# One gathered bank shared with VectorE, and the norms of four tiles per half computed earlier

**Profile.** One profiled execution on the slowest core, in us unless ns is written; L12 is line 12 of the kernel. 1 busy time (PEld: TensorE's weight loads), 2 busy tenths in 40 slices (PEclk: granted clock), 3 DMA queues, 4 the chain that ended last, 5 costly groups with the idle time before them and its releaser, 6 DMA issues. The chain is left out here.

```text
span 1460.0 us, 72310 instructions; the slowest of 8 cores (1445.7 to 1460.0 us)
## 1 busy us (share of the span) xinstructions
PE 1176.9 (81%) x31168; PEld 768.4 (53%) x31168; DVE 959.4 (66%) x1325; ACT 814.2 (56%) x1187; POOL 686.8 (47%) x566
## 2 busy tenths in 40 slices
PE   1578888888888988888888888885577879777788
PEld 0355565555555555555555555553444466543665
DVE  2266776676767777667765666765667467873776
ACT  0155555555555555555555555563339866489775
POOL 3176666766667666676666766676201000011000
PEclk9789999999999999999999999996558789888999
DMA  9812222222222222222222222113124285741958
GB/s 155 145 39 43 45 46 53 47 43 45 46 53 47 45 47 46 52 46 49 45 45 45 50 43 42 27 30 74 30 73 152 77 273 157 235 153 42 279 144 241
DMA packets 75173, 122.35 MB, mean 84 GB/s; under 512 B 13408, under 2 KB 38000, under 8 KB 74864
## 3 DMA queue, kind: packets, MB, share of 16 engines
q1 hardware_dynamic: 48128, 92.30, 21.1%
q0 software_dynamic: 26736, 25.44, 13.2%
HBM read 117.93 MB, written 41.94 MB: 110 GB/s over the span
## 5 line engine op out<-in xcount | busy, mean ns | idle before, releaser
L807 DVE CAST W<-psW 128x1024 bf16<-128x1024 f32 x160 | 195.1, 1219 | 100.5 <-PE psW L602 98.5
L403 ACT CAST B<-psX 128x1024 bf16<-128x1024 f32 x128 | 129.8, 1014 | 87.4 <-PE psX L570 87.4
L803 DVE TENSOR_TENSOR AI<-A,eye 128x1024 bf16<-128x1024 bf16 x160 | 118.5, 757 | 44.2 <-ACT A L399 43.1
L1058 POOL TENSOR_TENSOR psel<-permT_sb,gmask_sb 128x256 bf16<-128x256 bf16 x32 | 19.8, 620 | 269.3 <-DVE permT_sb L1287 244.1
L519 PE MATMUL psD<-xnf,wq_sb 128*128 128x128 bf16 x2048 | 132.7, 224 | 14.3 <-DMA wq_sb<-wqT 7.9
L486 PE MATMUL psD<-wk_sb,xnf 128*128 128x512 bf16 x512 | 128.8, 397 | 18.3 <-DMA wk_sb<-wkT 13.1
L399 ACT CAST A<-psX 128x1024 bf16<-128x1024 f32 x128 | 130.2, 1017 | 19.0 <-PE psX L570 18.8
L495 PE MATMUL psD<-wv_sb,xnf 128*128 128x512 bf16 x512 | 128.8, 385 | 13.0 <-DMA wv_sb<-wvT 11.7
L545 PE MATMUL psD<-wo_sb,o_fm 128*128 128x512 bf16 x512 | 131.9, 393 | 1.3 <-issue 1.0
L519 PEld LDWEIGHTS psD<-xnf,wq_sb 128*128 128x128 bf16 x2048 | 120.5, 100 | 19.0 <-issue 16.2
L358 POOL TENSOR_TENSOR Ms_sb<-M_sb,b 128x1024 bf16<-128x1024 bf16 x31 | 68.7, 2215 | 128.8 <-DVE M_sb L851 128.8
(11 more groups left out here) (136 smaller groups left out, 2594.5 us busy)
## 6 DMA issues: line engine op xcount, KB each, us to landing
ring<-f1d SPq DMA_DIRECT2D x64, 256.0 KB, 4.0
ring<-f2d SPq DMA_DIRECT2D x64, 256.0 KB, 5.5
out<-ring SPq DMA_DIRECT2D x64, 256.0 KB, 4.0
xy<-x SPq DMA_DIRECT2D x68, 128.0 KB, 2.4
f1d<-f1w POOLq DMA_DIRECT2D x128, 64.0 KB, 2.5
f2d<-f2w POOLq DMA_DIRECT2D x128, 64.0 KB, 2.7
x1d<-x1b SPq DMA_DIRECT2D x64, 128.0 KB, 1.8
xy<-x1d SPq DMA_DIRECT2D x32, 256.0 KB, 3.1
```

Of the source, the lines that this page charges most:

```text
L403: s.copy(B[k][:], psX[:, 0:1024]).then_inc(s_b, 1)
L803: v.tensor_tensor(heads(AI[k][:, :]), heads(A[k][:, :]), by_mask(eye2), ALU.add).then_inc(s_ai, 1)
L807: v.tensor_copy((Wf if k == 5 else W[k % 2])[:], psW[:, 0:1024]).then_inc(s_w, 1)
```

**Old kernel.**

| | before |
|---|---|
| time, median of 3 | 1457.8 us (1455.39 to 1459.32) |
| profiled execution | 1463.14 us |
| its span, slowest core | 1460.0 us (cores 1445.7 to 1460.0) |
| PE busy | 1176.9 us (81%) |
| DVE busy | 959.4 us (66%) |
| ACT busy | 814.2 us (56%) |
| POOL busy | 686.8 us (47%) |

**Reference program.**

```python
def _L0_ffn_ref(x, controller, f1, f2, bias):
    grouped = x.reshape(x.shape[:-2] + (-1, 16, d))            # groups of 16 tokens
    logits = jnp.einsum('...btd,des->...btes', grouped, controller) + tie
    perm = (logits == jnp.max(logits, axis=-3, keepdims=True)).astype(x.dtype)
    sel = jnp.einsum('...btd,...btes->...besd', grouped, perm)   # one token per expert slot
    inner = jax.nn.relu(jnp.einsum('...besd,desf->...besf', sel, f1) + bias)
    inter = jnp.einsum('...besf,esfd->...besd', inner, f2)
    out = jnp.einsum('...besd,...btes->...btd', inter, perm)
    return out.reshape(x.shape)

x = L0_attn_x                                                    # (16, 2048, 1024)
x = x + _L0_attn_ref(_layernorm(x), Wq, Wk, Wv, Wo, alpha, beta) # chunks of 64, 16 heads
x = x + _L0_ffn_ref(_layernorm(x), controller, f1, f2, bias)
```

**Change tried.** The last gather step (q = 3) of a tile is copied by two engines: ScalarE takes half h = 0, VectorE half h = 1. Tiles 0 to 3 of each half are normed before the gather stage: those of the first half in the last two steps of attention, those of the second half between the expert pairs 16 to 28 of the first half, where their loads now lie as well. Within a gather stage statistics, logarithm and norm are left for tiles 4 to 15.

```diff
+NPRE = 4
@@ attention, act
                 if i >= NT + 1:
-                    choice_ln(s, env, i - NT - 1)
+                    choice_ln(s, env, 2 * (i - NT - 1))
+                    choice_ln(s, env, 2 * (i - NT - 1) + 1)
@@ attention, dve
                 if i == NT + 2:
-                    choice_stats(v, env, 1)
+                    choice_norm(v, env, 0)
+                    choice_norm(v, env, 1)
...
+                if i == NT + 2:
+                    choice_stats(v, env, 2)
+                    choice_stats(v, env, 3)
                 if ends:
                     x1_half(e, 0)
...
                 if i == NT + 1:
                     choice_stats(v, env, 0)
+                    choice_stats(v, env, 1)
                 if i == NT + 2:
-                    choice_norm(v, env, 0)
+                    choice_norm(v, env, 2)
+                    choice_norm(v, env, 3)
@@ phase B
+        def gathered_ps(q):
+            return P[q % 2][:, 0:1024].rearrange("p (h cb r) -> p h cb r", h=2, cb=4)
@@ sync
                 for p in range(NR, 32):
                     load_pair(32 * half + p)
+                    if half == 0 and 16 <= p < 16 + NPRE:
+                        load_y(p)
...
-                    if half == 0 and 2 <= tl < 2 + NY:
-                        load_y(16 + tl - 2)
+                    if half == 0 and 2 <= tl < 2 + NY - NPRE:
+                        load_y(16 + NPRE + tl - 2)
@@ act
             def gathered(n, q):
                 s.wait_ge(s_pg, 4 * n + q + 1)
-                s.copy(gather_place(n, q),
-                       P[q % 2][:, 0:1024].rearrange("p (h cb r) -> p h cb r", h=2, cb=4)).then_inc(s_ga, 1)
+                h = 1 if q == 3 else 2
+                s.copy(gather_place(n, q)[:, 0:h, :, :], gathered_ps(q)[:, 0:h, :, :]).then_inc(s_ga, 1)
...
-                    if j + 4 < 16:
+                    if NPRE <= j + 4 < 16:
                         choice_ln(s, env, n + 4)
...
+                    if half == 0 and 17 <= p < 17 + 3 * NPRE and p % 3 == 2:
+                        choice_ln(s, env, 16 + (p - 17) // 3)
...
-                    if half == 0 and tl in (9, 11):
-                        choice_ln(s, env, 16 + (tl - 9) // 2)
@@ pe
                 if 4 * n + q > 1:
                     t.wait_ge(s_ga, 4 * n + q - 1)
+                if n > 0 and q == 1:
+                    t.wait_ge(s_gv, n)
@@ dve
-                for j in range(-2, 17):
+                for j in range(-2, 18):
                     n = 16 * half + j
-                    if j + 3 < 16:
+                    if NPRE <= j + 3 < 16:
                         choice_norm(v, env, n + 3)
...
-                    if j + 4 < 16:
+                    if NPRE <= j + 4 < 16:
                         choice_stats(v, env, n + 4)
...
+                    if 0 <= j - 2:
+                        v.wait_ge(s_pg, 4 * (n - 2) + 4)
+                        v.tensor_copy(gather_place(n - 2, 3)[:, 1, :, :], gathered_ps(3)[:, 1, :, :]).then_inc(s_gv, 1)
...
+                    if half == 0 and 16 <= p < 16 + 3 * NPRE and p % 3 == 1:
+                        choice_stats(v, env, 16 + (p - 16) // 3)
+                    if half == 0 and 18 <= p < 18 + 3 * NPRE and p % 3 == 0:
+                        choice_norm(v, env, 16 + (p - 18) // 3)
...
-                    if half == 0 and tl in (8, 10):
-
-                        choice_stats(v, env, 16 + (tl - 8) // 2)
-                    if half == 0 and tl == 13:
-                        choice_norm(v, env, 16)
```

More of the change, by code:

```diff
@@ L934, in phase_b @@
     s_ga = sem("b_ga")
+    s_gv = sem("b_gv")
     s_w = [sem(f"b_w{r}") for r in range(NR)]
@@ L1232, in pe @@
                 t.wait_ge(s_ga, 4 * 16 * (half + 1))
+                t.wait_ge(s_gv, 16 * (half + 1))
                 t.wait_ge(s_pselT, 16 * (half + 1))
```

**Effect.** About level: a run takes 0.44% less time than it did.

The changed kernel takes 1449.5 us (median of 20 runs, 1446.1 to 1468.7) against 1456.5 us for the kernel before on the same chips: ratio 0.9956, 95% interval 0.9942 to 0.997, so 6.4 us faster (4.4 to 8.4). 1453.8 us with a range of 1446 to 1460 had been forecast, "-4" from the 1457.8 us of three runs. The longest of the 20 is an execution in which one die ran at a lower clock (0.89 to 0.90, elsewhere 0.93), and the ratio leaves it out.

The account below looks back on a forecast made before the run. It took ScalarE, then VectorE, to bound the steady gather, DMA and VectorE to fill the expert stage, and PE to bound the rows stage. -7 + 1.5 + 1.5 - 3.5 + 4 - 0.5 = -4 gave 1453.8 us, range 1446 to 1460.

Parts of the forecast that it names:

- the rest of the gather stages: Both gather stages after their starts: steady part +1.5 us and tail -3.5 us, together -2 us.
- Start of a gather stage: First transpose of y to first gather matmul: 14.05 us falls to 10.5, so -3.5 us per half, -7 in all.
- One pair of statistics in attention's last chain: End of attention: one pair of statistics, about 1.5 us, enters the last serial VectorE-TensorE chain, +1.5 us.
- Steady gather at full clock: Half bank's 0.6 us on VectorE fills its 0.41 us wait; VectorE becomes the bound, +0.2 per tile, +1.5 us.
- Tail of a gather stage: Six tiles at four ScalarE evictions lose half of one, partly given back: -0.3 us each, -3.5 over both halves.
- where the clock is low: Gather loop at 1.2 GHz runs through bank 2 and TensorE, so no gain there.
- First expert stage: Four y loads (1 MB, 3.7 us) and 8.2 us of VectorE work enter; half overlaps idle time, +4 us.
- Rows stage: Rows stage after the first half's experts, taken as PE-bound, gives back 0.5 us.
- The strongest case against: Expert stage pays loads and VectorE work in turn (+8 to +10), starts gain 2 us a half: 1463 us; slower 0.12.

**Why the prediction was right, point by point.**

The change made the kernel 6.4 us faster (ratio 0.9956, 0.9942 to 0.997), and two causes stand behind it: half of the last gathered bank copied by VectorE instead of ScalarE (alone: ratio 0.996, phase B, which is all behind attention, 5.4 us shorter) and the norms of four tiles per half done ahead (alone: ratio 0.9972, phase B 5.0 us shorter, less 2.0 us at the end of attention). Each alone is clear of noise by its time; what the norms add to the bank is read from the stages of single profiles, 4.4 us less 2.0.

The forecast of -4 us had the right sign and the right mechanisms but for one. Its range of 1446 to 1460 us held the time. By stages it was, for the starts of the two gather stages, the end of attention, the rest of the gather stages, the first expert stage and the rows stage, -7, +1.5, -2, +4 and -0.5 us; measured were -8.7, +2.0, -2.9, +2.8 and -1.8. All but the end of attention were forecast on the cautious side, so the terms didn't cancel by luck, and the sum came out too small.

- **Start of a gather stage, forecast -3.5 us a half.** Right, and larger: 13.8 to 9.2 us and 13.9 to 9.8, so -8.7 and not -7. The reason given, that only eviction, maximum and comparison would be left between TensorE's pieces, holds but for one pair of statistics (tile 4's), for which TensorE still waits 1.18 us. The forecast left out TensorE's clock, which explains little of it. In the first half it was 0.50 to 0.58 over this stretch and is 0.66 to 0.80 now; but in the kernel with the first half's norms ahead alone four cores had 0.54 to 0.56 and took 9.5 us, so some 0.3 us of the 4.6 are the clock's. In the second half the changed kernel takes 9.1 us on cores at 1.00 and 10.3 at 0.60, the kernel before 13.9 us at anything from 0.56 to 0.66, so some 0.5 us of the 4.1. A function table load of ScalarE (1.28 us) also stood inside this stretch before, where VectorE waited 2.12 us for the norm behind it and TensorE 2.67 us for the next y; now it stands at the end of it, and its wait falls behind the first gather matmul. About 0.6 to 0.9 us a half is given back behind the first gather matmul (70.9 to 71.8 us and 67.4 to 68.0 us with the norms ahead alone). In the first half this is seen: the norm of tile 4 waits 1.40 us for ScalarE, which loads that table first, and the fifth turn starts 1.5 us behind the first gather matmul, 0.5 us in the kernel before (means over the cores). The Trainium skill, page "ScalarE: Activation LUTs", section "What ACT_TABLE_LOAD costs", gives 1283 ns for the load, which is what the trace shows, and for a switch to another set of functions 1380 ns of drain on top, which this trace doesn't show (whether this load switches sets isn't known): the next activation starts 1.29 us after the load does, and the load started 0.13 us after the statistics it waited for.
- **One pair of statistics in attention's last chain, forecast +1.5 us.** Right in kind: from attention's last half of x1 to the product that follows it on VectorE 2.11 became 3.81 us, +1.7, and the whole way to the first turn +2.0.
- **Steady gather at full clock, forecast +1.5 us because VectorE becomes the bound.** This step failed. VectorE did become the bound, but at 4.08 us a tile, below the 4.13 of before. The forecast took the 0.41 us wait ahead of the norm for all the slack there was. Counted from start to start there was more. From VectorE's copy of pselT to the norm 0.68 us passed; in the changed kernel the instruction behind that copy starts 0.20 us after it, so 0.48 us could be filled, not 0.41, since instructions that follow each other without a wait overlap. A second wait of 0.15 us, with no mark of its own in the timeline, stood behind the norm: from norm to yf (VectorE's copy of the turned tile) 0.60 us passed, 0.45 now. yf reads the turn, and began 0.11 us after the turn's end; the turn had been held up behind a gather matmul that waited 0.52 us for ScalarE. 0.48 + 0.15 = 0.63 us is a little more than the 0.60 us that a half bank takes on VectorE to the next start, hence 4.08 instead of 4.13. In the changed kernel the turn is over 0.66 us before yf begins. Over five steady tiles the bank alone gained 0.4 us in the first half and nothing in the second, and added to the norms ahead 0.4 us in each, where the forecast had +1.5 over both. Timeline of the kernel before (core 0), then of the changed one (core 7):

```profile
1106.33 0.27 DVE L1290 COPY pselT_sb<-P 128x256 bf16<-128x256 bf16 x1
...
1106.56 0.40 PE L1148 MATMUL P<-psel,xy 64*128 64x256 bf16 x4 [0.52 <-ACT R L1070]
...
1106.88 0.62 PE L1115 MATMUL P<-ident_bf,xy 128*128 128x128 bf16 x8
...
1107.01 0.55 DVE L136 TENSOR_SCALAR xy<-xy,mv_y,rstd_y 128x1024 bf16<-128x1024 bf16 x1 [0.41 <-ACT rstd_y L130]
...
1107.61 0.69 DVE L1271 COPY yf<-P 128x1024 bf16<-128x1024 bf16 x1
```

```profile
1100.57 0.62 PE L1129 MATMUL P<-ident_bf,xy 128*128 128x128 bf16 x8
...
1100.60 0.27 DVE L1307 COPY pselT_sb<-P 128x256 bf16<-128x256 bf16 x1
1100.80 0.67 DVE L1311 CAST R<-P 128x512 bf16<-128x512 f32 x1
...
1101.40 0.53 DVE L137 TENSOR_SCALAR xy<-xy,mv_y,rstd_y 128x1024 bf16<-128x1024 bf16 x1
...
1101.85 0.68 DVE L1288 COPY yf<-P 128x1024 bf16<-128x1024 bf16 x1
```

- **Tail of a gather stage, forecast -3.5 us over both halves.** Right, in kind and in sum: where VectorE has no more statistics the intervals of the last five tiles sum to 16.95 us with the bank alone and to 19.44 before in the first half, and to 17.68 and 18.52 in the second, 3.3 us together. It isn't the even 0.3 us a tile of the forecast: 0.5 in the first half, 0.2 in the second. Why the halves differ isn't shown. With the rest of the gather stages, where the clock is low and no gain was expected, the bank alone gives 3.3 us in the first half and 1.8 in the second.
- **First expert stage, forecast +4 us from 1 MB of loads and 8.2 us of VectorE work.** Right: +2.8 with the change and +3.7 with the norms alone. Issuing the loads earlier, when DMA is idle, took 2.0 us off the stage, to 57.7; the kernels that have neither loads nor statistics there take 56.9, 55.9 and 56.1 us, so VectorE's work costs about 1.4 us. Both figures are good to about 1 us, which is how far the stage scatters between kernels with the same code in it. That 8.2 us of work cost so little fits an engine that waits while the weights come in: in the kernel before VectorE was busy 5.09 of 10 us in the middle of the stage, at DMA 93% busy.
- **Rows stage, forecast -0.5 us since it is PE-bound.** Too small: 53.3 became 51.5 us, and 53.3 us again with the second half's norms put back into it. The stage is PE-bound only while VectorE copies and adds. In the kernel before, the statistics of tiles 16 and 17 stand ahead of an eviction there, and the scatter matmul waits 0.83 us for it; TensorE is idle for 1.65 us of 10 in that stretch. Afterwards there is no such stretch: TensorE has 9.91 to 10.00 us in each 10 from 10 to 50 us into the stage. Window and timeline of before (core 0), then a window of after (core 7):

```profile
1240.00:1250.00 10.00, 8.35 (x106) 5.38 (x104) 8.93 (x16) 6.63 (x9) 0.00 (x0) 1.00 0.92 295
```

```profile
1239.92 0.69 DVE L117 BATCH_NORM_STATS2 bst_y<-xy 128x6 f32<-128x512 bf16 x1
...
1241.43 1.26 DVE L1303 COPY ring<-P 128x1024 bf16<-128x1024 bf16 x2
1242.45 0.62 PE L1202 MATMUL P<-ring,pselT_sb 128*64 128x512 bf16 x4 [0.83 <-DVE ring L1303]
```

```profile
1231.00:1241.00 10.00, 9.91 (x133) 6.78 (x131) 7.26 (x10) 6.60 (x7) 0.00 (x0) 1.00 0.93 291
```

The strongest case against (the first expert stage pays 8 to 10 us and the starts gain only 2 us a half) did not come about in either part.

For the second half alone the norms ahead are near break-even as they stand: without them phase B takes 378.7 us and with them 379.2. What they save in the start (3.8 us) and in the rows stage (1.8) is spent mostly in the expert stage (3.6), some 2 us of it on loads in a stretch where DMA is full. With those loads issued before the experts phase B takes 376.6 us. By the timed ratios (0.9956, 0.9926 and 0.9934, each known to 0.2 or 0.3%) the three can't be told apart.

What stays open: why the 15.5 us between the two profiled spans are double what 20 runs show. The attention of the profiled execution of before was 1.6 to 5.1 us longer than in the five others, which is chance as far as these runs go. The clock's share in the starts is read from cores that happened to differ in it; no run set it. Whether the second pair of statistics in attention would cost nothing at another place was not tried.

**What to carry to other kernels.**

When a job is moved to an engine with little slack, count the slack from start to start over one full turn of the loop, and ask of each operation whether it would have started earlier if the old bound were gone. The waits that the profile marks are a lower bound of that slack: here 0.41 us was marked, 0.63 was there. And when a stage gets shorter and its granted clock differs too, look for cores of either kernel at the other's clock before putting the gain down to the change: here they left about 8 of the 8.7 us to it.

Work that is moved ahead brings its loads with it. Put the loads where DMA is idle, and the work where its engine waits for something else; these needn't be the same place. And compare stages, averaged over the cores, rather than spans: the spans of two single executions differed by more than twice the effect.

**What the runs showed of the hardware.**

The attention part varied between two executions of the same attention code (before, and the shared bank alone) by 5.1 us in the mean of the cores (1065.3 and 1060.2) while the starts of the gather stages agreed within 0.5 us for the same code, so differences of a few us in a whole span say little, and the same differences in a short stage are firm. TensorE's granted clock differed between cores in the same stretch of the same program: from the first turn to the first gather matmul of the second half the changed kernel had 0.60 to 1.00, and took 10.3 us at 0.60, 10.0 to 10.2 at 0.78 to 0.80 and 9.1 at 1.00. VectorE instructions without a wait between them start before the one ahead has ended: the 0.27 us copy of pselT was followed after 0.20 us, a 0.67 us eviction after 0.60. A 256 KB load took 2.7 us to land beside idle queues and 6.9 us among weights at 270 to 340 GB/s (median of four; 6.3 to 7.7 on other cores). One ScalarE eviction of 128x512 took 578 ns where 128x1024 took 1015, so half a bank costs a little more than half the time.
